# Nine transposes a head in place of twelve, with ScalarE copies that merge two probability tiles

**Profiler page.** One profiled execution on the slowest core, in us unless ns is written; L12 is line 12 of the kernel. 1 busy time (PEld: TensorE's weight loads), 2 busy tenths in 40 slices (PEclk: granted clock), 3 DMA queues, 4 the chain that ended last, 5 costly groups with the idle time before them and its releaser, 6 DMA issues. The chain is left out here.

```text
span 253.6 us, 4088 instructions; the slowest of 8 cores (238.8 to 253.6 us)
## 1 busy us (share of the span) xinstructions
PE 240.5 (95%) x1340; PEld 215.0 (85%) x1340; DVE 191.8 (76%) x342; ACT 135.5 (53%) x266; POOL 156.1 (62%) x139
## 2 busy tenths in 40 slices
PE   6799699999999999999999999999999999999984
PEld 4767587898999998999899889999899898888872
DVE  3585969899987488918994689948894996895474
ACT  5176666626563475427652756347544663872441
POOL 2050637698875766778558867796669846857200
PEclk9688888888888888888888888888899999999999
DMA  5998253760265314440454025321530154110001
GB/s 135 216 265 273 59 142 97 219 167 0 52 173 131 99 41 109 119 128 5 105 141 128 0 55 154 83 83 41 149 88 16 44 148 103 43 43 0 3 1 41
DMA packets 22213, 24.72 MB, mean 97 GB/s; under 512 B 3904, under 2 KB 16688, under 8 KB 22192
## 3 DMA queue, kind: packets, MB, share of 16 engines
q1 hardware_dynamic: 22048, 24.46, 36.4%
q10 hardware_dynamic: 144, 0.00, 0.0%
HBM read 13.70 MB, written 0.26 MB: 55 GB/s over the span
## 5 line engine op out<-in xcount | busy, mean ns | idle before, releaser
L249 POOL TENSOR_TENSOR turn<-turn,swapped 128x512 f32<-128x512 f32 x31 | 41.4, 1336 | 23.4 <-DMA swapped<-turn 23.3
L254 POOL TENSOR_TENSOR kT_lo<-turn,kT_hi 128x512 fp32r<-128x512 f32 x29 | 39.1, 1356 | 19.3 <-ACT kT_hi L691 19.1
L892 DVE SCALAR_TENSOR_TENSOR turn<-work,bk_t,rot_k 128x1024 f32<-128x1024 f32 x32 | 40.9, 1278 | 4.8 <-PE work L411 2.9
L679 ACT ACTIVATE probs<-probs,neg_max 128x512 f32<-128x512 f32 (+1 forms) x32 | 30.0, 938 | 21.9 <-DVE neg_max L882 21.3
L882 DVE CUSTOM_DVE_ANT_0 probs<-scores,mask_t 128x512 f32<-128x512 f32 (+1 forms) x32 | 30.3, 952 | 6.7 <-PE scores L447 6.6
L911 DVE TENSOR_TENSOR gT_lo<-work,gT_hi 128x512 fp32r<-128x512 f32 x15 | 10.3, 690 | 26.1 <-ACT gT_hi L701 26.1
L701 ACT ACTIVATE gT_hi<-work 128x512 fp32r<-128x512 f32 x15 | 9.0, 599 | 34.6 <-PE work L481 34.6
L684 ACT ACTIVATE pT_early_hi<-turned 128x512 fp32r<-128x512 f32 x32 | 19.0, 597 | 12.7 <-PE turned L465 12.6
L481 PE MATMUL work<-pT_early_hi,h_tok_hi 128*128 128x512 f32 (+1 forms) x64 | 24.6, 384 | 0.4 <-DVE pT_early_lo L906 0.4
L906 DVE TENSOR_TENSOR pT_early_lo<-turned,pT_early_hi 128x512 fp32r<-128x512 f32 x32 | 21.6, 684 | 3.0 <-ACT pT_early_hi L684 2.9
L481 PE MATMUL work<-pT_early_hi,h_tok_lo 128*128 128x512 f32 (+1 forms) x64 | 23.8, 373 | 0.0
(11 more groups left out here) (183 smaller groups left out, 657.4 us busy)
## 6 DMA issues: line engine op xcount, KB each, us to landing
swapped<-turn SPq DMA_DIRECT2D x64, 128.0 KB, 2.3
wk_raw<-in_L_attn_Wk SPq DMA_DIRECT2D x8, 256.0 KB, 2.9
wq_raw<-in_L_attn_Wq SPq DMA_DIRECT2D x8, 256.0 KB, 3.7
swapped_q<-turn_q SPq DMA_DIRECT2D x32, 64.0 KB, 2.0
wv_raw<-in_L_attn_Wv SPq DMA_DIRECT2D x8, 256.0 KB, 3.0
wo_raw<-in_L_attn_Wo SPq DMA_DIRECT2D x8, 256.0 KB, 3.3
swapped<-in_x SPq DMA_DIRECT2D x4, 256.0 KB, 5.5
wmod_late<-in_L_wmod SPq DMA_DIRECT2D x2, 512.0 KB, 9.7
```

The source lines that it names most:

```text
L249: engine.tensor_tensor(k_turned(h % 2, c), k_turned(h % 2, c), swapped[:, h % 2, c, :], ALU.add).then_inc(k_added, 1)
L254: engine.tensor_tensor(kT[1][:, h % 2, at], k_turned(h % 2, c), kT[0][:, h % 2, at], ALU.subtract).then_inc(k_lo, 1)
L679: nc.scalar.activation(prob_tile(t), prob_tile(t), ACT.Exp, bias=neg_max[:, h % 2, t:t + 1], scale=-1.0, accum_out=row_sum[:, h % 2, t:t + ...
L892: nc.vector.scalar_tensor_tensor(out=turn[:, h % 2, c], in0=src, scalar=bk[:, h:h + 1], in1=rot_k[:, :, c * CH:(c + 1) * CH], op0=ALU.add, ...
```

**Old kernel.**

- time, median of 3 runs: 253.43 us (246.91 to 255.46)
- span of the profiled execution: 253.6 us on its slowest core, 238.8 to 253.6 over the cores
- busy on the slowest core (4): TensorE 240.5 us (95%), VectorE 191.8, GpSimd 156.1, ScalarE 135.5
- core 3: span 242.2 us, mean granted TensorE clock 0.993
- core 4: span 253.6 us, mean granted TensorE clock 0.866

**Reference program.**

```python
h = layernorm(x) * (1 + ca) + sa            # x: 2 x 1024 x 256, float32
q, k, v = (h @ W + b for each of q, k, v)   # 16 heads of 128
q, k = rotary(q) * 128 ** -0.5, rotary(k)
attn = softmax(where(causal, -max, q @ k.T))
x = x + ga * ((attn @ v) @ Wo + bo)
h = layernorm(x) * (1 + cb) + sb
x = x + gb * (base(h) + shared(h) + routed_top2(h))
```

**Patch.** The blocks of tokens are put in the order 3, 2, 1, 0, 4, 5, 6, 7. In tile 1 the queries of blocks 4, 5 and 6 have masked keys, whose probabilities are zero, and in tile 0 those of blocks 3, 2 and 1 have live ones; with the new order three copies put the latter into the columns of the former, so that a head has 9 blocks to transpose instead of 12. ScalarE makes the copies, in the last two heads VectorE. The transposed parts lie in 9 slots of one tensor, the groups of transposes have 3 blocks each, and `gather` is done in two parts. Beside this the score of tile 1 comes before that of tile 0, the queries of head h+2 are projected ahead of the first transposes in every head, and their sums and low parts for both heads of a pair are made in the odd head. The last two heads and the orders of the other engines follow.

```diff
+BLOCKS = (3, 2, 1, 0, 4, 5, 6, 7)
+SLOTS, MERGED = 9, 3
+Q_AT = (P, 0)
-TURNS = ((0, 0), (1, 0), (1, GT))
+TURNS = (((1, 0), (1, 1), (1, 2)), ((1, 3), (0, 3), (1, 4)), ((1, 5), (1, 6), (1, 7)))
+TURN_SLOTS = (slice(0, 6, 2), slice(6, 9), slice(1, 6, 2))
+GATHER_FIRST, GATHER_REST = (3, 4), (0, 1, 2, 5, 6, 7)
...
             def turn_probs(h, i):
-                t, j0 = TURNS[i]
-                pe.wait_ge(exp_done, QT * h + t + 1)
-                if h >= 1 and i < 2:
-                    pe.wait_ge(pt_lo, turn_count(h - 1, i))
+                if i == 0:
+                    pe.wait_ge(exp_done, nth(h, 1))
+                    if h >= 1:
+                        pe.wait_ge(pt_lo, turn_count(h - 1, 2))
+                elif i == 1:
+                    pe.wait_ge(exp_done, QT * (h + 1))
+                    if h >= 1:
+                        pe.wait_ge(pt_lo, turn_count(h - 1, 1))
+                else:
+                    pe.wait_ge(merged, h + 1)
+                    if h == HEADS - 2:
+                        claim("t2", h)
+                    else:
+                        pe.wait_ge(pt_lo, turn_count(h, 0))
...
-                for j in range(GT):
-                    at = PROB_AT[t] + (j0 + j) * P
+                for n, (t, j) in enumerate(TURNS[i]):
+                    at = PROB_AT[t] + j * P
...
+            def gather(p, k, blocks):
...
+                pe.wait_ge(pt_lo, turn_count(2 * p + 1, 1 if blocks is GATHER_FIRST else 2))
+                for j in blocks:
+                    late = max(j - GT, 0) * OWN_IN_BLOCK
+                    to = P if j >= GT else P + (j + 1) * OWN_IN_BLOCK
+                    slot = 2 * j if j <= GT else 2 * (j - GT) - 1
...
@@ TensorE, heads 0 to 13
-                for t in range(h == 0, QT):
-                    score(h, t)
+                if h == 0:
+                    score(0, 1)
+                else:
+                    score(h, 1)
+                    score(h, 0)
                 if h % 2 == 0:
+                    keys(h + 2, 0)
                     if pair_done:
                         values(h - 2)
-                    keys(h + 2, 0)
+                    queries(h + 2)
                     turn_probs(h, 0)
+                    turn_probs(h, 1)
+                    keys(h + 2, 1)
                     if pair_done:
                         values(h - 1)
-                    else:
-                        queries(h + 2)
-                    turn_probs(h, 1)
                     turn_probs(h, 2)
-                    if pair_done:
-                        queries(h + 2)
-                    keys(h + 2, 1)
                 else:
                     if pair_done:
                         project(h - 3)
                     keys(h + 2, 0)
+                    queries(h + 2)
                     turn_probs(h, 0)
-                    queries(h + 2)
                     turn_probs(h, 1)
-                    turn_probs(h, 2)
                     if pair_done:
                         project(h - 2)
                     keys(h + 2, 1)
+                    turn_probs(h, 2)
                     for k in range(KC):
-                        gather(h // 2, k)
+                        gather(h // 2, k, GATHER_FIRST)
+                    for k in range(KC):
+                        gather(h // 2, k, GATHER_REST)
...
@@ ScalarE
+            def merge_tiles(h):
+
+                act.wait_ge(exp_done, QT * (h + 1))
+                for g in range(MERGED):
+                    rows = slice(g * OWN_IN_BLOCK, (g + 1) * OWN_IN_BLOCK)
+                    last = nc.scalar.activation(prob_tile(1)[rows, (JB - MERGED + g) * P:N],
+                                                prob_tile(0)[rows, g * P:MERGED * P], ACT.Copy)
+                last.then_inc(merged, 1)
...
+                elif h >= 1:
+                    exponential(h, 1)
+                    exponential(h, 0)
+                    probs_hi(h, 0)
+                    keys_hi(h + 1, 0)
+                    probs_hi(h, 1)
+                    merge_tiles(h)
+                    probs_hi(h, 2)
+                    queries_hi(h + 1)
+                    queries_hi(h + 2)
+                    keys_hi(h + 1, 1)
...
@@ VectorE
-                early = h % 2 == 0 and h >= 2
-                if early:
-                    queries_add(h + 1)
+                maximum(h, 1)
                 if h >= 1:
                     maximum(h, 0)
...
                     queries_lo(h + 1)
+                    queries_add(h + 2)
+                    queries_lo(h + 2)
```

More of the change, by code:

```diff
@@ L203, in turn_bank, with nth @@
         def turn_bank(h, i):
-            if i < 2:
-                return turned[i]
-            return bank("t2", h) if h == HEADS - 2 else scores[0]
+            own_bank = bank("t2", h) if (h, i) == (HEADS - 2, 2) else turned[i % 2]
+            return own_bank[:, 0:len(TURNS[i]) * P]
+        def nth(h, t):
+            return QT * h + (t if h == 0 else QT - 1 - t) + 1
         def turn_count(h, i):
@@ L430, in score @@
                 if h >= 1:
-                    pe.wait_ge(max_done, QT * (h - 1) + t + 1)
-                    if t == 0 and h < HEADS - 1:
-                        pe.wait_ge(pt_lo, turn_count(h - 1, 2))
+                    pe.wait_ge(max_done, nth(h - 1, t))
                 else:
@@ L467, in turn_probs @@
+                if h == 0 and i < 2:
+                    pe.wait_ge(htok_ok, JB)
+                out_ps = turn_bank(h, i)
+                for n, (t, j) in enumerate(TURNS[i]):
+                    at = PROB_AT[t] + j * P
+                    mm = nc.tensor.transpose(out_ps[:, n * P:(n + 1) * P], probs[:, at:at + P], ident[:, :])
+                    if n == 0 and (h, i) == (HEADS - 2, 2):
                         mm.then_inc(work_ready, 1)
                 mm.then_inc(t_ready, 1)
-            def gather(p, k):
-                out_ps = claim(f"g{k}", p)[:, :].rearrange("p (e q) -> p e q", e=2)
+            def gather(p, k, blocks):
+                out_ps = claim(f"g{k}", p) if blocks is GATHER_FIRST else bank(f"g{k}", p)
+                out_ps = out_ps[:, :].rearrange("p (e q) -> p e q", e=2)
@@ L483, in gather @@
-                mm.then_inc(work_ready, 1)
+                pe.wait_ge(pt_lo, turn_count(2 * p + 1, 1 if blocks is GATHER_FIRST else 2))
[3 more added lines that the diff above has]
+                    slot = 2 * j if j <= GT else 2 * (j - GT) - 1
+                    for n, (x, z) in enumerate(PASSES):
+                        seen = pT[z][:].rearrange("p e s q -> p e (s q)")[:, :, slot * P + late:slot * P + to]
+                        mm = nc.tensor.matmul(out_ps[:, :, late:to], h_tok[x][:, j, k * P:(k + 1) * P], seen,
+                                              start=j == GATHER_FIRST[0] and n == 0, stop=j == GATHER_REST[-1] and n == 2)
@@ L485, in values @@
+                if blocks is GATHER_REST:
+                    mm.then_inc(work_ready, 1)
             def values(h, chunks=range(KC)):
@@ L573, in _ @@
                     keys(h + 2, 1)
+                    turn_probs(h, 2)
                     for k in range(KC):
-                        gather(h // 2, k)
+                        gather(h // 2, k, GATHER_FIRST)
+                    for k in range(KC):
+                        gather(h // 2, k, GATHER_REST)
                         if (h, k) == (HEADS - 3, 0):
-                            for t in range(QT):
-                                score(h + 1, t)
+                            score(h + 1, 1)
+                            score(h + 1, 0)
             h = HEADS - 2
[L581 to L584, removed]
+            turn_probs(h, 0)
+            turn_probs(h, 1)
+            score(h + 1, 1)
+            turn_probs(h, 2)
+            score(h + 1, 0)
             values(h - 2)
@@ L589, in _ @@
             turn_probs(h + 1, 1)
-            turn_probs(h + 1, 2)
             project(h - 1)
             for k in range(KC):
-                gather(h // 2, k)
+                gather(h // 2, k, GATHER_FIRST)
+            turn_probs(h + 1, 2)
+            for k in range(KC):
+                gather(h // 2, k, GATHER_REST)
             for k in range(KC):
@@ L675, in exponential @@
             def exponential(h, t):
-                act.wait_ge(max_done, QT * h + t + 1)
+                act.wait_ge(max_done, nth(h, t))
                 if h >= 2:
@@ L732, in _ @@
             for h in STEPS:
+                splits = due(SPLIT, h)
                 if h == -1:
@@ L757, in _ @@
                     exponential(h, 1)
[L758 to L763, removed]
-                    keys_hi(h + 1, 1)
-                for n, pair in due(SPLIT, h):
+                    queries_hi(h + 1)
+                    probs_hi(h, 0)
+                    merge_tiles(h)
+                    probs_hi(h, 1)
+                    keys_hi(h + 1, 1)
+                    probs_hi(h, 2)
+                elif h >= 1:
+                    exponential(h, 1)
+                    exponential(h, 0)
```

(119 more changed lines are left out.)

46 lines of the change are left out of this document (15 added, 31 removed).

**Outcome.** New time over old: 1.0432, so slower.

The changed kernel is slower: its median is 256.5 us (256.0 to 261.0, 4 runs) beside 254.44 us for the kernel before (246.91 to 256.78, 4 runs), and the ratio is 1.0432 with a 95% interval of 1.0302 to 1.0562. The ratio compares undisturbed runs alone, and the median of before also holds runs at a lower granted clock, such as the profiled one of 253.6 us with two cores at 0.87, so the ratio is larger than the medians say; in the later batches the kernel before had a median of 246.01 us. The profiled execution took 256.94 us, with spans of 248.9 to 255.1 us over the cores and granted TensorE clocks of 0.967 to 1.000.

A forecast was written before the change was run, and what follows sets the result against it. TensorE's issue and the waits between its instructions were taken to set the time. 4.8 + 3 - 1.5 gave about 6 us off 253.43, about 246, or 241 at the fastest clocks; forecast 243 us, range 236 to 250.

The forecast's parts named there:

- transposes left out: On TensorE, 3 of 12 transposes leave every head, 48 in all, for 4.8 us off the path.
- shorter waits for queries: On core 3, scores wait 6.0 us for the two parts of the queries; perhaps half, 3 us, should end.
- the wait for the merge copies: TensorE's third group of transposes waits for ScalarE's three small copies in some heads, taking 1 to 2 us back.
- an allowance for a better clock: From 253.43 us the sum gives about 246, or about 241 at the clocks of the fastest earlier time; forecast 243.
- The price of a transpose: On TensorE, four transposes cost 0.35 to 0.44 us between group starts, about 0.10 us each.
- The copies' price: ScalarE's three small copies were put at 1.2 us a head, estimated from an eviction of 0.58 us.
- The strongest way to the other side: In ScalarE's queue, copies behind evictions come 1 us late in 16 heads, query waits unhelped: about 258 us; slower 0.11.

**Why the prediction was wrong.**

The forecast was 243 us, 4% below the median of 253.43 us; the kernel became 4.3% slower. Of these 10.4 us the terms of the sum (transposes left out, shorter waits for queries, less the wait for the merge copies) gave about 6 to 7; the rest was an allowance for a better clock and no effect of the change.

The main cause is an order in ScalarE's queue. In odd heads the change puts the copy of the second chunk of keys behind two copies of queries, whose sums now come at the end of the head. GpSimd waits for this copy of keys: 5.67 us in heads 7 and 8 and 39.5 us over the whole kernel on core 0, where the kernel before had 9.8. It then has the output weights Wo scaled only 4.17 us after the even head's first score, instead of 1.97 with the copy of keys moved ahead. The change also puts ScalarE's split of Wo, which needs the scaled weights, ahead of the exponentials of even heads. So ScalarE stood idle for 1.88 us, and the exponential of head 8 began 1.85 us after its maximum was there. TensorE stalled ahead of two groups of transposes, about 0.92 and 0.43 us, in each of the even heads 4 to 12, and for 0.66 and 0.42 us in head 2. With the copy of keys alone moved ahead of the copies of queries the ratio to the kernel before fell from 1.0432 to 1.0002. With the split alone moved behind the exponentials it fell to 1.0158, with both to 0.9983, and the early split alone in the kernel before left that at 1.0019: one chain, and the link whose removal gives everything back is the late copy of keys.

Point by point:

- What bounds the kernel, and the step that failed. The prediction said that TensorE's issue sets the time and that ScalarE has some 40% free, and so it gave ScalarE's work one price, that of the merge copies. That TensorE set the time of the kernel before, its trace bears out: there TensorE was busy for the whole of the steady 30 us. The step that failed is what it put at nothing: the new order of ScalarE's queue, with the copy of keys behind two copies of queries, which the diff shows, and the split of Wo ahead of the exponentials, which the diff as printed leaves out. That order cost 1.44 us in a pair of heads of the steady part (25.42 us, and 23.98 with the keys moved ahead). ScalarE was 66% busy in the stretch from 90 to 120 us of the changed kernel, up from 60%, and yet it was on the path, as was GpSimd with 77%: each waited for the other, and while ScalarE waited 1.88 us at the split, the exponential behind it waited too.
- The price of a transpose: about 0.10 us each, from the distance between starts and not from the length of a record. This held: three take 0.25 to 0.30 us where four took 0.35 to 0.44. The Trainium skill calls matmul busy time a bad metric for how close a kernel is to its roofline (the limit that the hardware sets), because matmuls are pipelined (Trainium Kernel Development and Optimization, Performance Expectations). Here the busy time did not show the loss: TensorE was busy for 224.2 us on core 3 before and for 223.0 us on core 0 after, cores with a mean clock of 0.993 and 1.000, while their spans were 242.2 and 252.9 us.
- The wait of scores for queries: half of 6.0 us was to end. The wait for the low part fell from 3.7 us in the kernel before to 1.0 us after, and the one of 2.2 us in head 10 is gone. That of 2.3 us for the high part stays at 1.4 to 2.4 us on the two cores read, at the start of the loop. The term of 3 us was about right.
- The copies' price and the wait for them: 1.2 us a head on ScalarE and 1 to 2 us in all on TensorE were forecast. The three copies take 1.25 us, and the transposes waited 1.7 us for them. Taking two of the three away shortened an odd head by 0.39 us and an even one by nothing; over seven odd heads that is 2.7 us, so the forecast of the wait was somewhat low.
- The strongest way to the other side: 258 us, with the copies late in each of 16 heads by 1 us and the query waits unhelped. That 258 comes out from the fastest time, 246.91 us, and not from the median of 253.43, which the same terms take to about 265. From 246.91 the size was near, but by luck: the mechanism was another, since with two of the three copies taken away the ratio was still 1.0376.

Even without the stall there is no 2% in the change. With the keys moved ahead the pair takes 23.98 us and the kernel before 23.91. Six transposes at 0.1 us should have made 0.6 us of difference; 0.4 of it goes to the copies in the odd head, as their removal shows. In the even head, with the keys moved, a wait is left that the records of TensorE's matmuls hide and those of its weight loads show, here on core 4 in head 8 ahead of the second group of transposes (the bracket is idle time, ended by the exponential, L698):

```profile
133.97 0.31 PEld L476 LDWEIGHTS turned<-ident_t,probs 128*128 128x128 f32 x3 [0.37 <-ACT probs L698]
```

The six transposes of the first two groups took 0.93 us there (133.35 to the next product at 134.28), and 0.58 in head 7, the odd head ahead of it, where the same wait is not seen. So the 0.3 us that three transposes should save in an even head go to a wait for the second exponential; no run took that wait away. In the last two heads there are waits of 1.2 us for the low part of the last group of transposes (0.4 in the kernel before), 1.0 for a release by VectorE and 0.6 for the values (none of that size before), and the stretch from the first score of head 15 to the end took 35.1 us against 32.7 in the kernel before; no run took these apart, so that part of the loss stays open.

**What to carry to other kernels.**

Where a change reorders the queue of an engine that is not the bottleneck, go through that queue instruction by instruction and ask for each what it waits for and what stands behind it; a free 40% says nothing about this. In this kernel an instruction that waited for a later engine belonged behind those that feed the bottleneck, and a copy that another engine waited for belonged ahead of those that must wait themselves. When a stall shows up, follow its chain back to the first engine that sat idle for long: here moving the one copy at that root gave back the whole loss, while moving the instruction next to the stall gave back about two thirds of it.

**What the runs showed of the hardware.**

In these traces the cost of a small ScalarE copy goes by its columns and hardly by its partitions. With 32 partitions, copies of 128, 256 and 384 float32 columns took 0.31, 0.42 and 0.51 us, from which I estimate about 0.1 us for 128 columns and 0.2 us fixed. On all 128 partitions a copy of 384 columns out of PSUM took 0.49 us and one of 512 columns 0.58 to 0.64 us; these write float32r, so the comparison is not of the partitions alone. VectorE made the same three copies of 32 partitions in 1.25 us, as long as ScalarE's 1.25, in the last two heads.
